# Order of the work in the last attention units and the first feed-forward tiles: a gate product and an up product ahead of an output product, statistics of tile 3 behind those of tile 2

## The edit

On TensorE the first `gate_up` of tile 0 (one gate and one up product) goes ahead of the output product of unit 60. On ScalarE the copy of tile 0's transposed rows changes places with `high_ot(60)`, and the rounding of tile 1's rows goes from behind the exponentials of unit 62 to behind those of unit 63. On VectorE `low_ot(60)` goes ahead of the row maximum of unit 62; the maximum and scale of tile 1's rows move behind `norm_q(63)`; `int_x(1, 1)` moves behind `normalise(63)`; the statistics of tile 3 move from behind the last `add_out` to the work on unit 63, and wait only for that tile's own sum.

```diff
@@ ScalarE
+            high_ot(UNITS - 4)
             copy_xqt(0, 0)
-            high_ot(UNITS - 4)
             exps(UNITS - 2)
-            x_work(UNITS)
             silu(0, 0, 0)
             silu(0, 0, 1)
             high_ot(UNITS - 3)
             silu(0, 0, 2)
             exps(UNITS - 1)
+            round_x(1, 1)
             high_ot(UNITS - 2)
@@ VectorE
             def x_stats(t, i):
                 if isinstance(t, int) and t <= 3:
-                    dve.wait_ge(acc_done, UNITS - TILES + t + 1 if t < 3 else UNITS)
+                    dve.wait_ge(acc_done, UNITS - TILES + t + 1)
@@
-                    elif stage == 2:
+                    elif stage == 2 and i == 0:
                         x_max(i, i)
                         x_clip(i, i)
                         x_scale(i, i)
@@
+            low_ot(UNITS - 4)
             row_max(UNITS - 2)
-            low_ot(UNITS - 4)
             norm_q(UNITS - 1)
+            x_max(1, 1)
+            x_clip(1, 1)
             normalise(UNITS - 2)
-            int_x(1, 1)
+            x_scale(1, 1)
+            gate_up(0, 0, 0)
             add_out(UNITS - 4)
-            gate_up(0, 0, 0)
+            gate_up(0, 0, 1)
             x_stats(2, 0)
-            gate_up(0, 0, 1)
+            low_ot(UNITS - 3)
             x_aggr(2, 0)
-            low_ot(UNITS - 3)
             gate_up(0, 0, 2)
             row_max(UNITS - 1)
+            x_stats(3, 1)
             add_out(UNITS - 3)
+            x_aggr(3, 1)
             normalise(UNITS - 1)
+            int_x(1, 1)
             low_ot(UNITS - 2)
             gate_up(0, 0, 3)
             h_max_of(0, 0)
@@
             add_out(UNITS - 1)
-            x_stats(3, 1)
             gate_up(1, 1, 2)
-            x_aggr(3, 1)
             gate_up(1, 1, 3)
             x_max(3, 1)
+            dve.wait_ge(acc_done, UNITS)
@@ TensorE
             transpose_x(0, 0)
             scores(UNITS - 2)
-            out_product(UNITS - 4)
             pe.wait_ge(t_done, TURNS)
             pe.wait_ge(v_lo_done, UNITS)
             gate_up(0, 0, 0)
+            out_product(UNITS - 4)
             pe.wait_ge(qn_done, UNITS)
             gate_up(0, 0, 1)
             pv(UNITS - 3)
```

## The program it belongs to

```python
def reference(x, ctx, Wq, Wk, Wv, Wo, q_norm_w, k_norm_w, w_gate, w_up, w_down):
    x = x + xattn(layernorm(x), ctx)     # q, k rms-normalised; softmax(q k^T / sqrt(128)) v, then @ Wo
    return x + ffn(layernorm(x))

def act_quant(x):                        # per row
    scale = 127.0 / clip(max(abs(x)), 1e-5)
    return clip(round(x * scale), -128.0, 127.0) / scale

def weight_quant(w):                     # ternary
    scale = clip(mean(abs(w)), 1e-5)
    return clip(round(w / scale), -1.0, 1.0) * scale

def bitlinear(x, w):
    return act_quant(x) @ weight_quant(w).T

def ffn(x):                              # 512 -> 1376 -> 512
    return bitlinear(silu(bitlinear(x, w_gate)) * bitlinear(x, w_up), w_down)
```

## The kernel as it stood

| | before |
|---|---|
| median of 3 executions | 711.76 us (709.82 to 712.0) |
| profiled execution, its own time | 709.61 us |
| span of the profiled execution | 707.8 us |
| TensorE (PE) busy | 673.0 us, 95% |
| VectorE (DVE) busy | 588.0 us, 83% |
| ScalarE (ACT) busy | 497.7 us, 70% |
| GpSimd (POOL) busy | 398.0 us, 56% |
| granted TensorE clock | 0.999 of full speed |

### Profiler output for the unedited kernel

The page is one execution under the profiler, slowest core; times in us unless marked ns, Lnnn a source line. Parts: engine busy times, 40 slices in busy tenths (PEclk is TensorE's granted clock), DMA queues, the critical chain, the costliest instruction groups (busy, mean ns, idle before and its releaser), DMA issues.

```text
span 707.8 us, 15157 instructions
## 1 busy us (share of the span) xinstructions
PE 673.0 (95%) x4843; PEld 437.7 (62%) x4843; DVE 588.0 (83%) x1352; ACT 497.7 (70%) x1868; POOL 398.0 (56%) x528
## 2 busy tenths in 40 slices
PE   7686899999999999999999999999999999989996
PEld 6463566666666666666666666666666666545663
DVE  5788898688868887788789987998799877787985
ACT  5686568677876788577766786678667645576884
POOL 1667666566665765576556666666666656631200
PEclk9999999999999999999999999999999999999999
DMA  8597377756975688567755886488854543530011
GB/s 274 127 206 154 74 162 172 143 97 168 186 139 111 141 196 155 108 140 156 154 116 117 178 168 124 99 181 175 136 105 105 97 83 66 76 51 11 30 46 45
DMA packets 200287, 89.73 MB, mean 127 GB/s; under 512 B 182673, under 2 KB 182801, under 8 KB 200209
## 3 DMA queue, kind: packets, MB, share of 16 engines
q1 hardware_dynamic: 200208, 88.78, 60.5%
HBM read 42.60 MB, written 2.10 MB: 63 GB/s over the span
## 4 chain that ended last, share of the span: by engine, by line
PE 61%; DVE 22%; POOL 6%; issue 5%; ACT 4%; DMA 1%; SPq 0%; DVEq 0%; POOLq 0%; ACTq 0%
PE b_o L1345 6%; PE b_o L1347 5%; PE b_o L1346 5%; PE b_q L1345 5%; PE b_q L1347 5%; PE b_q L1346 5%; PE b_kv L1345 5%; PE b_kv L1346 5%; PE b_kv L1347 5%; DVE ws L835 4%; PE b_o L1524 2%; PE b_up L1491 2%; DVE acc L996 2%; DVE qn L942 2%; DVE prob L985 2%
## 5 line engine op out<-in xcount | busy, mean ns | idle before, releaser
L642 ACT ACTIVATE prob<-b_s,s_neg,wstat 128x128 f32<-128x128 f32 x256 | 113.6, 454 | 88.9 <-DVE s_neg L953 88.8
L1345 PE MATMUL b_kv<-ws,kvt 128*128 128x256 f16 x512 | 140.5, 274 | 1.2 <-DMA kvt<-xs 1.1
L1346 PE MATMUL b_kv<-ws,kvt 128*128 128x256 f16 x512 | 140.5, 274 | 0.0
L1347 PE MATMUL b_kv<-ws,kvt 128*128 128x256 f16 x512 | 140.4, 274 | 0.0
L529 POOL TENSOR_TENSOR qs<-qn,qs 128x512 f16<-128x512 f32 x64 | 85.9, 1343 | 68.0 <-DVE qs L947 66.8
L1345 PE MATMUL b_q<-ws,kvt 128*128 128x512 f16 x256 | 97.2, 380 | 12.2 <-DVE qn L942 11.5
L1345 PE MATMUL b_o<-ws,ot 128*128 128x512 f16 x256 | 97.0, 379 | 3.2 <-DVE ot L978 3.2
L1347 PE MATMUL b_o<-ws,ot 128*128 128x512 f16 x256 | 97.0, 379 | 0.0
L1346 PE MATMUL b_o<-ws,ot 128*128 128x512 f16 x256 | 97.0, 379 | 0.0
L1347 PE MATMUL b_q<-ws,kvt 128*128 128x512 f16 x256 | 97.0, 379 | 0.0
L1346 PE MATMUL b_q<-ws,kvt 128*128 128x512 f16 x256 | 97.0, 379 | 0.0
(11 more groups left out here) (173 smaller groups left out, 1761.1 us busy)
## 6 DMA issues: line engine op xcount, KB each, us to landing
f_raw<-w_ffn SPq DMA_DIRECT2D x48, 352.0 KB, 3.5
w_raw<-w_attn SPq DMA_DIRECT2D x32, 336.0 KB, 3.7
w_raw<-w_attn SPq DMA_DIRECT2D x16, 352.0 KB, 3.6
w_raw<-w_attn SPq DMA_DIRECT2D x16, 256.0 KB, 3.2
acc<-x SPq DMA_DIRECT2D x8, 256.0 KB, 3.5
ctx_raw<-ctx_t SPq DMA_DIRECT2D x8, 256.0 KB, 4.3
qt<-qs SPq DMA_TRANSPOSE x128, 2.7
y<-res SPq DMA_DIRECT2D x8, 256.0 KB, 2.0
```

The lines of the kernel that those rows point to most:

```text
L642: e = act.activation(prob[:, i, :], b_s[:, i * P:(i + 1) * P], ACT.Exp, bias=s_neg[:, i:i + 1], scale=s_scale, accum_out=p_sum[:, i:i + 1])
L1345: pe.matmul(dst, hi, rhi, start=first, stop=False)
L1346: pe.matmul(dst, hi, rlo, start=False, stop=False)
L1347: return pe.matmul(dst, lo, rhi, start=False, stop=last)
```

## A guess before measuring

The prediction took TensorE, 95% busy at full clock, to bound the kernel. Its terms, +0.3 - 1.1 = about -0.8 us, gave 710.9 us, from 709.0 to 712.4: no change beyond the bound (chance 0.64).

## Measured

The edit saved 0.56% of the run time.

| | before | changed | ratio, 95% interval |
|---|---|---|---|
| first timing, median | 711.88 us (709.82 to 712.08, 4 executions) | 706.5 us (706.26 to 709.31, 4) | 0.9944 (0.993 to 0.9959) |
| second timing, another chip job | 710.63 us (708.02 to 712.15, 19) | 708.11 us (706.05 to 709.05, 9) | 0.9962 (0.9948 to 0.9977) |

The ratio is the one on record, not the quotient of the two medians, which would be 0.9924 (5.4 us) in the first timing; with four executions on each side a median is loose. The executions of one kernel spread over 3 to 4 us.

What follows compares the result with a forecast made beforehand.

Steps and rivals of the forecast that it cites:

- Filling the first wait gains 0.9 us, capped by the queries' transfer: Ahead of output product 60, the gate-and-up product fills 2.26 us; unit 63's scores, behind its queries' transfer, come only 0.9 us earlier.
- The later `int_x` of tile 1 loses about 1.2 us and leaves output product 62 0.2 to 0.4 us late: On VectorE `int_x` follows the last cast of the probabilities, ending near 633.7; output product 62 starts near 635.2, not 634.84.
- Tile 3 returns 1.1 us: Ahead of the first down product: with statistics some 15 us earlier, its wait of 1.16 us goes, 1.1 us back.
- The sum, -0.8 us, is all that the change does: Whole kernel: +0.3 - 1.1 = about -0.8 us, 0.1% of the time; later steps of the loop are TensorE's own work.
- the first two terms: Up to output product 62: the 0.9 us gain and its loss to the later `int_x`, together +0.3 us.
- the third: Tile 3's earlier statistics remove the wait ahead of the first down product: -1.1 us.
- The forecast slower case: Tile 1's transposition 1.5 us later still, its rounding standing before `high_ot`; the end near 713.2 us; chance of slower 0.09.

## Afterwards

### Why the kernel became faster, and where the prediction failed

The prediction was no change, 710.9 us within 709.0 to 712.4; measured were 706.5 us against 711.88, ratio 0.9944. The direction was right, and the mechanisms it named are there, but the size is about five times the forecast of 0.8 us, and the part that is shown to belong to the order, 1.84 us, is more than twice that. The steps that failed are the prices of the terms of the sum and the clock, which the sum left out; they stand below.

**The main cause.** The new order takes waits of TensorE out of the hand-written stretch. From the query product of unit 63, ahead of which nothing was changed, to the first down product it takes 37.87 us before and 36.03 after (36.03 and 36.01 in two more traces of the new order): 1.84 us. Most of it is tile 3: from output product 62 to the first down product 14.10 us instead of 15.75, 1.65 us less, and just as much in every trace with the early statistics. With only these statistics moved the stretch is 1.35 us shorter, with everything else moved and the statistics left where they were 0.35. The times agree with the traces: with short idle matmuls on constants in the gaps of TensorE ahead of the last down product in both kernels, and in the 2.26 us wait ahead of output product 60 of the old one, the medians differ by 1.82 us (708.85 against 707.03); with 11 and 6 executions, their second digit is luck.

**The second part: the clock.** In one trace of the old order the granted clock fell to 1.2 GHz about 1.2 us after the end of a wait of 2.27 us ahead of output product 60, with matmuls 0.43 instead of 0.22 us apart, and the stretch took 1.69 us more. In the two other traces that have this wait (2.26 and 2.27 us) the clock held. The Trainium skill (TensorE: Matmul & The Clock Gate, "HAM oscillation — how this bites in real kernels") describes a kernel in which waits longer than this one make the clock fall each time, so that the work behind them starts at half rate. The trace agrees on the half rate; here a shorter wait was enough, in one trace of three. With that wait filled by idle matmuls, and the gaps ahead of the last down product filled in both, the median of the old order went from 709.46 to 708.85 us and the highest time from 711.82 (12 executions) to 710.15 (11); so few executions do not show by themselves that the clock did it. The new order puts a gate and an up product into that wait. It has a wait nearly as long, 1.92 us ahead of tile 1's transposition; the clock held behind it in all four traces of that order, but four are too few to say that it always does.

**The third part: chance.** The last down product stands behind three short waits in either kernel, and at the lower clock takes 4.22 us instead of 2.54 (4.14 in the trace of the new order without the early statistics). In the first profile of the changed kernel it did, which hid 1.68 us of the gain; with the gaps ahead of it filled, the changed kernel stayed within 706.37 to 707.78 us. Ahead of the changed stretch the executions of one kernel already lie 1.55 us apart. Both medians of the first timing were drawn to the side that makes the gain larger. The four executions of the kernel before (711.88 us; the forecast's base, 711.76, was three of them) lie some 1.3 us above its 48 later ones, whose medians were 710.5 and 710.63. Of the four executions that gave 706.5 us, three lay at 706.3 to 706.6, near the one (706.05) whose trace has neither loss; timed again, the same kernel had a median of 708.11 us and a ratio of 0.9962 (0.9948 to 0.9977), 2.7 us. Not all of this spread is TensorE's: in two of those nine executions 0.6 and 1.0 us more than usual lie outside the recorded span. That some 1.8 of the 4.0 us of the first ratio (0.0056 x 711.88) belong to the order is shown; how the rest divides between the 2.26 us wait and chance is not, since no trace was taken of most executions.

**The steps of the prediction.**
- *Filling the first wait gains 0.9 us, capped by the queries' transfer.* `qn`, which starts that transfer, came 0.88 us earlier in the stretch, as forecast, but the scores of unit 63 came 1.44 earlier. The forecast took the 6.94 us from `qn` to these scores as fixed; in the changed kernel they were 6.38. The step that failed is the length of the transfer. In the trace that the forecast was read from, the weight load of the first scores came 4.53 us after the transfer's issue (2.98 us of issue on SyncE's queue); in the four traces of the new order it came 3.94 to 3.97 us after (2.51 us). The longer time is not the old order's own: its other traces have 3.14, 2.51 and 2.51 us of issue, and why they differ is open. In the old order a quick transfer gains next to nothing, because TensorE's own queue was ready for these scores only 0.04 us before they started (628.64 against 628.68); with the first wait filled by idle matmuls and a quick transfer, they start right behind a gate-and-up product with no wait, 15.93 us into the stretch instead of 15.96. The new order lifted that second cap too.
- *The later `int_x` of tile 1 loses about 1.2 us and leaves output product 62 0.2 to 0.4 us late.* The new wait came: 1.92 us ahead of tile 1's transposition. But the scores, and so the probabilities, were earlier still, and output product 62 came 0.19 us early. The sign of this term was wrong, by the 0.56 us of the term before it. The transposition and the product behind it took 1.40 us, not 1.56: rows overlap (products of 0.75 us start 0.58 apart), so a start minus a wait in brackets is too late by 0.16; the 0.15 us that the work on the statistics adds on VectorE goes the other way.
- *Tile 3 returns 1.1 us.* The mechanism is as forecast, and the size was 1.65. The wait of the down product, 1.16 us in brackets, is 1.32 from start to start. The other 0.33 is the delay of tile 2's gate products: in the old place the statistics (0.69 us) stood on VectorE ahead of a hidden part of tile 1 on which those products wait, and the prediction did not look at that part.
- *The sum, -0.8 us, is all that the change does.* By the traces the first two terms together were -0.19 instead of +0.3 and the third -1.65 instead of -1.1. Beside these sizes, a wait was priced at its length. The wait of 2.27 us cost 1.69 us more in the trace where the clock fell behind it, so taking it away can be worth more than its length shows in a trace where the clock held.
- *The forecast slower case,* tile 1's transposition 1.5 us later still, did not happen: the rounding between the exponentials and `high_ot` was over before VectorE came to `int_x`.

### What to carry to other kernels

Price a wait of TensorE by its length and by what the clock may do behind it: a trace of one execution may show the lucky case, so look at the granted clock and the spacing of matmuls behind each wait in more than one. When a step waits on a transfer, do not carry the transfer's time over from one trace (here 4.53 us in one, 3.94 to 3.97 in four others), and look at what else stood in the engine's own queue until then: the later of the two holds the step, and here they lay 0.04 us apart. The wait stood in brackets at the weight load of the scores and not at their matmul, so read both rows. When executions spread by more than the effect, measure the stretch from the last unchanged instruction to the first common one behind the change; here it agreed within 0.02 us over three executions of the new order while their spans differed by 3.2 us.

### What the runs showed of the hardware

TensorE also runs slowly at the start of some executions. The first group of key and value products, 12 to 24 us into the span: the kernel before, then the changed kernel in its second profile (behind the bar: busy us, mean ns of one, idle time).

```profile
L1346 PE MATMUL b_kv<-ws,kvt 128*128 128x256 f16 x8 | 3.1, 391 | 0.0
```

```profile
L1350 PE MATMUL b_kv<-ws,kvt 128*128 128x256 f16 x8 | 2.2, 272 | 0.0
```

In the first case a matmul took 391 ns, in the second 272, though the granted clock is given as 1.00 for that stretch in both. In the trace of the new order without the early statistics, with 420 ns, the column does give 0.50 from 12 to 18 us, which is 1.2 GHz; so the mean duration tells more than that column here. The slow start goes with a later query product of unit 63, long before anything that the change touches: in the four traces where these matmuls took 347 to 420 ns it starts at 612.58 to 612.95 us, in the four where they took 272 or 273 ns at 611.03 to 611.69. Each group holds two traces with TensorE's old order and two with the new one, so this part of the spread is not the change's.
